# Late rows from the turned rows, last projection from the accumulator copy, group 0 loaded alone, last expert tile by tile

## The chip, the cores and the metric

The kernel runs on one core of a Trainium2 chip. The metric is device time in microseconds of one execution; lower is better. Matrix products and transposes run on TensorE (PE), most elementwise work on VectorE (DVE) and ScalarE (ACT), and GpSimd (POOL) does some elementwise work and issues the DMAs whose rows are addressed by indices. The sync engine (SP) issues nearly all other DMAs from one queue, in program order.

## What is computed

One transformer-like layer on x of shape (2, 1024, 256), cut to what matters:

```python
cond = layernorm(((gelu(x @ Wsoma) * gate(x)) @ Wout))         # block a
q, k, v = split(cond @ Wqkv)                                     # 16 heads of 16
Kmat = exp(-(|k|^2 + |q|^2 - 2 k.q) * r_sigma)                   # no softmax
x1 = x + (Kmat @ v) @ Wproj + bproj
z = relu(x1 @ down_w[p] + down_b[p])                             # adapter of profile p
xf = layernorm(x1 + z @ up_w[p] + up_b[p]) * ln_g[p] + ln_b[p]
w, e = top_k(softmax(xf @ w_router), 2)                          # 8 experts, 512 slots each
out = x1 + scatter_add(w * (gelu(xf[slots] @ w1[e]) @ w2[e])) + bias
```

## The kernel before

The program has three stages that follow each other.

**Block a** makes q, k, v. Its products q and k are split into a high and a low part (`split_ok` counts them, u = 0 to 7: batch, q or k, half of the columns) and SP stores them to DRAM (`q_parts`, `k_parts`, L277), and after each batch the squared norms (`norm_parts`, L283). Group 0 and group 1 of the attention get their operands back from DRAM with `load_operands` (16 DMAs for a group, L621 and L624), which SP issues at u = 4, after the store of that unit.

**Block bc** is attention. It runs over 8 groups of 4 heads (groups 0 to 3 are batch 0), in each over two halves of 512 queries, in each over 8 tiles of keys and 2 pairs of heads: 256 units, 32 for a group, 16 for a piece (one half of a group). For unit n, TensorE makes the scores of unit n + 3 (L1061), does a side step if there is one for n, and after every second unit adds probabilities by values into one accumulator bank (L1071); ScalarE takes the exponential of each unit (L1014). At the end of a piece VectorE copies the accumulator to `ost` (`evacuate`, L848), and SP stores it with 4 DMAs into `oT` (`store_half`, L716), where the head dimension is on the partitions as the projection needs it. VectorE starts with this block only after all stores of block a have landed (`nstored`).

The rows are handled in 4 chunks of 512. The side steps of chunk c (a fixed table, `AT` and `side`) are `proj` (L1099), `t1` (x1 turned, L1084), `z` (L1109), `y` (L1115), `t2` (normed rows turned, L1084), `lg` (router logits, L1126) and `pre` (counts of earlier rows per expert, L1133 and L1134). Chunks 0 and 1 are done between units 144 and 236, the first half of chunk 2 from unit 244. VectorE follows in the order of its own code: at unit n it first does the side step, and the evacuation of a finished piece stands at n % 16 == 1. What is left of chunk 2 (c2) and all of chunk 3 (c3) comes after the last unit, in the order `late`. This stretch is called the tail here. VectorE does in it `norm` (statistics, inverse root, normed rows), `choose` (top 2), `slots` and `gate_weights`; POOL makes the rows to dispatch out of the normed rows (`rows`, two operations of 128x1024, L803 and L805) and then issues the 8 scattering DMAs of a chunk (`dispatch`, L814).

**Block d** is the expert stage: 8 experts of 512 slots. Weights and activations are split into a high part (ScalarE) and a low part (VectorE). `turn` transposes the rows (L1350), `x_high` and `x_low` split them (L1296, L1240), `hidden(e, f)` is one of 8 hidden tiles (L1368), whose gelu and high part are ScalarE's (L1303, L1309) and whose low part is VectorE's (L1260), and `y_step(e, f)` adds tile f into all four row tiles of the output (L1377, L1379). The result of a row tile is weighted (L1327, L1273) and added to DRAM by one indirect DMA of POOL (L1229).

## Time and profile before

| what | value |
|---|---|
| median of 3 runs | 701.27 us (700.69 to 702.18) |
| the profiled execution | 703.61 us, span 701.8 us |
| TensorE busy | 615.2 us (88%) |
| ScalarE busy | 436.5 us (62%) |
| VectorE busy | 275.2 us (39%) |
| GpSimd busy | 144.2 us (21%) |
| mean granted clock of TensorE | 0.933 of 2.4 GHz |

The span is what the trace covers, from the first to the last event; the time of the execution is a little longer. All places below are microseconds from the span's start. A share of busy time is a mean over three stages with different limits, so the stages are read one by one.

### The profile page before, as it was taken

To read this page: it belongs to the slowest core of one execution; us is meant where nothing else is said; L and a number is where in the kernel's file an instruction comes from. 1 tells how busy PE (TensorE), PEld (TensorE's weight loads), DVE (VectorE), ACT (ScalarE), POOL (GpSimd) and SP (SyncE) were. 2 spreads that over 40 slices of the span, in tenths; PEclk is the share of its full clock that TensorE was granted. 3 is DMA by queue.
4 is the path that set the end of the run, shared out by engine and by line. 5 is a ranking of instruction groups with operands and counts; after the bars stand their busy time and mean duration, and the time that the engine had idled before them with its cause. 6 is when DMAs were issued, how large, how long until landed. Compare 5 with 4: busy or idle time off the path is not lost. (4 is left out here: it accounts for less than half of the span.)

```text
span 701.8 us, 8587 instructions
## 1 busy us (share of the span) xinstructions
PE 615.2 (88%) x3168; PEld 338.6 (48%) x3168; DVE 275.2 (39%) x628; ACT 436.5 (62%) x553; POOL 144.2 (21%) x126
## 2 busy tenths in 40 slices
PE   5999889969999999899999996830699999999992
PEld 1444566532222222333333342620488888888881
DVE  3299947420000000024214224453256555655531
ACT  2244244549999999679778873310467776767651
POOL 5300000001050000012050250375103313330233
PEclk9999999989999999999999998655599999999997
DMA  8250004895587293407090021310866553651222
GB/s 282 91 189 0 0 1 179 188 129 206 138 163 108 68 157 58 58 11 100 1 200 8 9 78 48 124 37 16 214 121 177 142 160 64 177 143 39 30 31 30
DMA packets 44027, 69.77 MB, mean 99 GB/s; under 512 B 7117, under 2 KB 32881, under 8 KB 43986
## 3 DMA queue, kind: packets, MB, share of 16 engines
q1 hardware_dynamic: 34306, 55.34, 32.6%
q0 software_dynamic: 9680, 13.89, 10.5%
q8 instruction: 25, 0.41, 0.3%
q14 instruction: 16, 0.13, 0.1%
HBM read 42.49 MB, written 26.35 MB: 98 GB/s over the span
## 5 line engine op out<-in xcount | busy, mean ns | idle before, releaser
L1014 ACT ACTIVATE probs<-ps_bc 128x1024 f32<-128x1024 f32 x256 | 239.9, 1284 | 41.0 <-PE ps_bc L1061 41.0
L1071 PE MATMUL ps_bc<-probs,vals 128*32 128x512 f32 x1024 | 139.0, 615 | 5.3 <-DVE ost L848 5.1
L1061 PE MATMUL ps_bc<-operands 52*128 52x512 f32 x512 | 114.4, 491 | 5.8 <-DMA operands<-norm_parts 5.4
L1061 PEld LDWEIGHTS ps_bc<-operands 52*128 52x128 f32 x512 | 46.5, 189 | 136.4 <-ACT probs L1014 113.6
L1229 POOL DMA_INDIRECT out_rows<-ye,tok x32 | 52.4, 1636 | 145.6 <-DVE ye L1273 138.3
L1260 DVE TENSOR_TENSOR hp<-stage,hp 128x512 fp32r<-128x512 f32 x64 | 44.3, 693 | 80.2 <-ACT hp L1309 80.2
L1303 ACT ACTIVATE stage<-ps_h 128x512 f32<-128x512 f32 x64 | 38.2, 598 | 53.1 <-PE ps_h L1368 53.0
L848 DVE COPY ost<-ps_bc 128x512 f32<-128x512 f32 x16 | 11.0, 689 | 124.1 <-PE ps_bc L1071 100.5
L1368 PE MATMUL ps_h<-xp,operands 128*128 128x512 f32 x192 | 52.1, 414 | 2.4 <-DVE xp L1240 2.4
L1368 PE MATMUL ps_h<-xp,w1p 128*128 128x512 f32 x192 | 49.0, 394 | 0.0
L1377 PE MATMUL ps_y<-w2p,hp 128*128 128x512 f32 x128 | 46.4, 397 | 0.8 <-DVE hp L1260 0.8
L1377 PE MATMUL ps_y<-operands,hp 128*128 128x512 f32 x128 | 46.3, 396 | 0.0
L814 POOL DMA_INDIRECT slot_rows<-drow,sloti x32 | 33.6, 1048 | 57.2 <-DVE sloti L960 35.9
L1309 ACT ACTIVATE hp<-stage 128x512 fp32r<-128x512 f32 x64 | 40.5, 632 | 5.4
L1368 PEld LDWEIGHTS ps_h<-xp,operands 128*128 128x128 f32 x192 | 36.2, 199 | 10.7 <-DVE xp L1240 2.8
L1071 PEld LDWEIGHTS ps_bc<-probs,vals 128*32 128x32 f32 x1024 | 20.3, 108 | 42.8 <-issue 31.8
L1368 PEld LDWEIGHTS ps_h<-xp,w1p 128*128 128x128 f32 x192 | 34.1, 188 | 6.8
L1379 PE MATMUL ps_y<-w2p,hp 128*128 128x256 f32 x128 | 36.0, 281 | 0.0
L1379 PE MATMUL ps_y<-operands,hp 128*128 128x256 f32 x128 | 36.0, 281 | 0.0
L796 POOL TENSOR_TENSOR xu<-xr,rowp 128x1024 f32<-128x1024 f32 x4 | 9.5, 2382 | 117.8 <-DVE xr L854 117.8
L526 PE MATMUL ps_a<-modT,wqkv_sb 128*128 128x512 f32 x64 | 28.1, 594 | 0.2 <-ACT modT L456 0.2
L773 POOL MEMSET before<- 128x128 f32 x1 | 0.2, 204 | 135.6 <-DMA norm_parts<-nparts 135.6
(179 smaller groups left out, 803.0 us busy)
## 6 DMA issues: line engine op xcount, KB each, us to landing
raw<-in_w SPq DMA_DIRECT2D x8, 1024.0 KB, 8.0
probs<-in_w SPq DMA_DIRECT2D x8, 1024.0 KB, 6.2
operands<-q_parts SPq DMA_DIRECT2D x48, 128.0 KB
operands<-k_parts SPq DMA_DIRECT2D x48, 128.0 KB
slot_rows<-xin POOLq DMA_DIRECT2D x8, 520.0 KB, 7.5
xin<-slot_rows SPq DMA_DIRECT2D x8, 520.0 KB, 4.4
q_parts<-xT_sb SPq DMA_DIRECT2D x4, 1024.0 KB, 4.7
k_parts<-somaT SPq DMA_DIRECT2D x4, 1024.0 KB, 12.7
```

The costliest lines, as they stand in the source:

```text
L526: last = nc.tensor.matmul(buf(o)[:, hs], lhsT(k), rhs(k, half), start=(k == 0), stop=(k == ks - 1))
L814: pool.indirect_dma_start(g.slots_dram, bass.IndirectOffsetOnAxis(ap=sloti[:, k, t:t + 1], axis=0), drow[:, t, :], None, bounds_check=NE * ...
L1014: a(probs[:, t2 % 3, 2 * pair:2 * pair + 2, :].rearrange("p a t -> p (a t)"), sc[n % 3], ACT.Exp).then_inc(exped, 1)
L1061: last = nc.tensor.matmul(sc[n % 3][:, 512 * a:512 * a + 512], qa[i][64 * a:64 * a + KQ, pair, t * P:(t + 1) * P], ka[i][64 * a:64 * a + K ...
L1071: last = nc.tensor.matmul(ps[32 * h:32 * h + 32, ACC, :], vals[:, grp, t, HD * h:HD * h + 32], probs[:, t2 % 3, h, :], start=(t == 0), sto ...
L1229: pool.indirect_dma_start(g.out, bass.IndirectOffsetOnAxis(ap=tok[i][:, t:t + 1], axis=0), ye[i][:, t, :], None, bounds_check=NROWS - 1, o ...
L1260: v.tensor_tensor(hp[:, 1, f, :], stage[:, n % 4, :], hp[:, 0, f, :].bitcast(F32), ALU.subtract).then_inc(hlo, 1)
L1303: a(stage[:, n % 4, :], ps_h[:, n % 2, :], ACT.Gelu_apprx_tanh).then_inc(gel, 1)
L1309: a(hp[:, 0, f, :], stage[:, n % 4, :], ACT.Copy).then_inc(hhi, 1)
L1368: last = nc.tensor.matmul(ps_h[:, n % 2, :], w1p[e % 2][:, u, k, f * P:(f + 1) * P], xp[e % 2][:, w, k * CAP:(k + 1) * CAP], start=(m == 0 ...
L1377: nc.tensor.matmul(ps_y[:, t, :], hp[:, 0, f, t * P:(t + 1) * P], both, start=(f == 0), stop=(f == FT - 1), skip_group_check=True)
L1379: return nc.tensor.matmul(ps_y[:, t, 0:E], hp[:, 1, f, t * P:(t + 1) * P], w2p[i][:, f, 0, :], start=False, stop=(f == FT - 1), skip_group ...
```

## The change

Six edits. (1) SP loads the operands of group 0 at u = 3 and those of group 1 at u = 5, before there is a store of u = 4; `wgT` moves in SBUF so that the memory written by the attention holds nothing still being stored. (2) In the loop over groups SP stores the accumulator copies first and then loads the operands of group + 2. (3) VectorE evacuates a piece at n % 16 == 0, ahead of a side step of the same unit. (4) The last projection (c3) takes the last group's second half from the accumulator copy `ost` itself, with a weight tile `wblk` that has the 16 rows of each head at the copy's partitions, and everything else from `oT` while the copy is made. (5) For c2 and c3 the rows to dispatch are turned back from `xfT` by TensorE (step `rw`) and copied by ScalarE (`turned_back`), and POOL's `rows` for them is gone; `norm(c3)` comes before `slots(c2)`, the low part of w1 before `choose(c3)`, and the low part of w2 goes to block d. (6) In block d the split of the rows is done by halves (k), and the last expert makes its output row tile by row tile after all hidden tiles.

```diff
+    wgT = sbuf(s, "wgT", [P, CT, N])
...
-    wgT = sbuf(s, "wgT", [P, CT, N])
...
-            if u == 4:
+            if u == 3:
                 for i in range(4):
                     sp.wait_ge(stored[i], 16)
                 sp.wait_ge(nstored, 16 * 4)
-                for grp in range(2):
-                    load_operands(sp, g, grp, g.loaded[grp])
+                load_operands(sp, g, 0, g.loaded[0])
+            if u == 5:
+                load_operands(sp, g, 1, g.loaded[1])
...
+    wblk = sbuf(s, "wproj_blocks", [P, E])
...
-    late = (two("proj", c3) + two("t2", c2) + two("t1", c3) + one("lg", c2) + one("z", c3) + two("y", c3) + one("pre", c2)
-            + two("t2", c3) + one("lg", c3) + one("pre", c3))
+    late = (two("proj", c3) + two("t2", c2) + two("t1", c3) + one("lg", c2) + one("z", c3) + two("rw", c2) + two("y", c3)
+            + one("pre", c2) + two("t2", c3) + one("lg", c3) + two("rw", c3) + one("pre", c3))
...
+            store_half(sp, grp, 0)
+            if grp < NG - 1:
+                store_half(sp, grp, 1)
             if grp + 2 < NG:
                 sp.wait_ge(pv, 2 * BT * (grp + 1))
                 load_operands(sp, g, grp + 2, loaded[grp % 2])
             if grp in (1, 2):
                 load_expert_half(sp, g, 0, grp - 1)
-            if grp == 6:
-                store_x1(sp, 0)
-            if grp == NG - 1:
-                store_half(sp, grp, 0)
-                store_x1(sp, 1)
-                store_x1(sp, 2)
-                store_half(sp, grp, 1)
-            else:
-                for half in range(2):
-                    store_half(sp, grp, half)
+            if grp >= NG - 2:
+                store_x1(sp, grp - (NG - 2))
+        store_x1(sp, 2)
         sp.wait_ge(pv, UNITS // PAIRS)
...
+        for h in range(HG):
+            row = (3 * HG + h) * HD
+            pool.dma_start(wblk[32 * h:32 * h + HD, :], g.Wproj[row:row + HD, :]).then_inc(wp_ok, 16)
...
         def dispatch(c):
-            pool.wait_ge(biased, c + 1)
+            if c < EARLY:
+                pool.wait_ge(biased, c + 1)
+            else:
+                pool.wait_ge(rw_ok, 2 * (c - EARLY + 1))
             pool.wait_ge(slot_ok, c + 1)
             pool.wait_ge(gw_ok, c + 1)
             for t in range(c * TC, (c + 1) * TC):
@@ -822,7 +827,6 @@
         for c in range(EARLY, CH):
             with_up_bias(c)
         for c in range(EARLY, CH):
-            rows(c)
             dispatch(c)
...
-            if n % PIECE == 1 and n > PIECE:
+            if n % PIECE == 0 and n:
                 evacuate(n // PIECE - 1)
...
             summed(c3, j)
+        norm(c3)
         slots(c2)
         gate_weights(c2)
-        norm(c3)
+        dve.wait_ge(g.whi, 1)
+        v.tensor_tensor(g.w1p0[:, 1, :, :], g.raw1[0][:, :, :], g.w1p0[:, 0, :, :].bitcast(F32), ALU.subtract).then_inc(g.wlo, 1)
         choose(c3)
         slots(c3)
         gate_weights(c3)
-        dve.wait_ge(g.whi, 1)
-        v.tensor_tensor(g.w1p0[:, 1, :, :], g.raw1[0][:, :, :], g.w1p0[:, 0, :, :].bitcast(F32), ALU.subtract)
-        v.tensor_tensor(g.w2p0[:, :, 1, :], g.raw2[0][:, :, :], g.w2p0[:, :, 0, :].bitcast(F32),
-                        ALU.subtract).then_inc(g.wlo, 1)
...
         def normed_turned(c):
             b = c * TC // BT
-            act.wait_ge(full, step["lg", c - 1, 0] + 1)
+            act.wait_ge(full, step["rw" if c > EARLY else "lg", c - 1, c - EARLY] + 1)
...
+        def turned_back(c):
+            for i in range(2):
+                o = ("rw", c, i)
+                act.wait_ge(full, step[o] + 1)
+                a(drow[:, t2l(c, i), 0:E], bank(o).rearrange("p (t e) -> p t e", e=E), ACT.Copy).then_inc(rw_ok, 1)
+
...
         a(zT[:, :], bank(o), ACT.Relu, bias=bd[:, c3 * TC // BT:c3 * TC // BT + 1]).then_inc(z_ok, 1)
+        turned_back(c2)
         act.wait_ge(g.wl[0], 32)
         a(g.w1p0[:, 0, :, :], g.raw1[0][:, :, :], ACT.Copy)
         a(g.w2p0[:, :, 0, :], g.raw2[0][:, :, :], ACT.Copy).then_inc(g.whi, 1)
         normed(c3)
         normed_turned(c3)
         soft(c3)
+        turned_back(c3)
...
+            elif st == "rw":
+                pe.wait_ge(t2_ok, CT * (c + 1))
+                for j in range(2):
+                    for k in range(CT):
+                        t = 2 * i + j
+                        last = nc.tensor.transpose(dst[:, (j * CT + k) * P:(j * CT + k + 1) * P], xfT[:, k, t * P:(t + 1) * P],
+                                                   ident[:, :])
+                last.then_inc(full, 1)
...
+        def last_projection():
+
+            b, half = B - 1, HG * HD
+            pe.wait_ge(ost_out[0][1], 64 * (NG // 2))
+            pe.wait_ge(ost_out[1][1], 64 * (NG // 2 - 1))
+            pe.wait_ge(wp_ok, 16 * HG)
+            dst = lambda t: bank(("proj", c3, t // 2))[:, t % 2 * E:(t % 2 + 1) * E]
+            ts = lambda t: slice((BT - TC + t) * P, (BT - TC + t + 1) * P)
+            for t in range(TC):
+                nc.tensor.matmul(dst(t), oT[:, b * CT, ts(t)], g.wproj_sb[:, 0, :], start=(t % 2 == 0), stop=False,
+                                 skip_group_check=True)
+                nc.tensor.matmul(dst(t), oT[0:half, b * CT + 1, ts(t)], g.wproj_sb[0:half, 1, :], start=False, stop=False,
+                                 skip_group_check=True)
+            pe.wait_ge(evac, 2 * NG)
+            for t in range(TC):
+                last = nc.tensor.matmul(dst(t), ost[1][:, ts(t)], wblk[:, :], start=False, stop=True, skip_group_check=True)
+                if t % 2:
+                    last.then_inc(full, 1)
         pe.wait_ge(g.ones_ok, 16 * 4 * 2)
         pe.wait_ge(g.val_ok, 2 * B)
@@ -1145,8 +1182,8 @@
                 routing(side[n])
             if n % PAIRS == PAIRS - 1:
                 values(n // PAIRS)
-        pe.wait_ge(evac, 2 * NG)
-        for o in late:
+        last_projection()
+        for o in late[2:]:
...
+                else:
+                    sp.wait_ge(g.wlo, 2)
...
-                dve.wait_ge(xhi, e + 1)
-                v.tensor_tensor(xp[e % 2][:, 1, :], ps_t[:, :], xp[e % 2][:, 0, :].bitcast(F32),
-                                ALU.subtract).then_inc(xlo, 1)
+                for k in range(CT):
+                    ks = slice(k * CAP, (k + 1) * CAP)
+                    dve.wait_ge(xhi, CT * e + k + 1)
+                    v.tensor_tensor(xp[e % 2][:, 1, ks], ps_t[:, ks], xp[e % 2][:, 0, ks].bitcast(F32),
+                                    ALU.subtract).then_inc(xlo, 1)
...
             x_low(0)
+            v.tensor_tensor(w2p[0][:, :, 1, :], raw2[0][:, :, :], w2p[0][:, :, 0, :].bitcast(F32), ALU.subtract).then_inc(g.wlo, 1)
...
             def x_high(e):
-                act.wait_ge(tr, e + 1)
-                a(xp[e % 2][:, 0, :], ps_t[:, :], ACT.Copy).then_inc(xhi, 1)
+                for k in range(CT):
+                    ks = slice(k * CAP, (k + 1) * CAP)
+                    act.wait_ge(tr, CT * e + k + 1)
+                    a(xp[e % 2][:, 0, ks], ps_t[:, ks], ACT.Copy).then_inc(xhi, 1)
...
                 for k in range(CT):
                     for t in range(ST):
                         last = nc.tensor.transpose(ps_t[:, k * CAP + t * P:k * CAP + (t + 1) * P],
                                                    xin[e % 2][:, t, k * P:(k + 1) * P], g.ident[:, :])
-                last.then_inc(tr, 1)
+                    last.then_inc(tr, 1)
             def hidden(e, f):
                 n = e * FT + f
-                if f == 0:
-                    pe.wait_ge(xlo, e + 1)
...
                 for k in range(CT):
+                    if f == 0:
+                        pe.wait_ge(xlo, CT * e + k + 1)
                     for u, w in ((0, 0), (0, 1), (1, 0)):
...
-                if e and f % 2 == 0:
+                if e == 0:
+                    pe.wait_ge(g.wlo, 2)
+                elif f % 2 == 0:
                     pe.wait_ge(plo, pieces_of(e) + 4 + f // 2 + 1)
...
+                    elif e == NE - 1:
+                        pass
...
             e = NE - 1
-            y_ready(e, FT - 2)
-            y_ready(e, FT - 1)
             for t in range(ST):
-                y_tile(e, FT - 2, t)
-                y_tile(e, FT - 1, t).then_inc(yp, 1)
+                pe.wait_ge(yc, ST * (e - 1) + t + 1)
+                for f in range(FT):
+                    if t == 0:
+                        y_ready(e, f)
+                    last = y_tile(e, f, t)
+                last.then_inc(yp, 1)
```

What this does to the order of instructions is shown at three places. The first is TensorE's queue after the last unit. Before, the rows from the last accumulation on (L1071) are:

```order
347 L1071 MATMUL ps_bc<-probs,vals 32x512 x4
348 L1099 MATMUL ps_bc<-wproj_sb,oT 128x256 x8
349 L1084 MATMUL ps_bc<-ident,y 128x128 x8
350 L1084 MATMUL ps_bc<-ident,xr 128x128 x8
351 L1126 MATMUL ps_bc<-wr,xfT 128x8 x8
352 L1109 MATMUL ps_bc<-x1T,wd 128x512 x2
353 L1115 MATMUL ps_bc<-wu,zT 128x256 x4
354 L1133 MATMUL ps_bc<-chosen,before 128x32
```

In the changed program the same place, from the end of the part of the projection that reads `oT` (8 products, of which the last is the first row here):

```order
355 L1165 MATMUL ps_bc<-wproj_sb,oT 128x256
356 L1169 MATMUL ps_bc<-wproj_blocks,ost 128x256 x4
357 L1094 MATMUL ps_bc<-ident,y 128x128 x8
358 L1094 MATMUL ps_bc<-ident,xr 128x128 x8
359 L1136 MATMUL ps_bc<-wr,xfT 128x8 x8
360 L1119 MATMUL ps_bc<-x1T,wd 128x512 x2
361 L1144 MATMUL ps_bc<-ident,xfT 128x128 x8
362 L1125 MATMUL ps_bc<-wu,zT 128x256 x4
363 L1151 MATMUL ps_bc<-chosen,before 128x32
```

The projection has grown from 8 to 12 products, and 8 transposes (L1144) stand between `z` and `y`. The second place is VectorE's queue in the tail, around the gate weights of c2. Before:

```order
209 L938 RECIPROCAL zz<-zz 128x4
210 L939 COPY drow<-zz 128x4
211 L940 TENSOR_TENSOR drow<-ex,zz 128x4
212 L886 BN_STATS stats_c<-y 128x6 x4
213 L889 BN_AGGR mv_c<-stats_c 128x2 x4
```

In the changed program, around the same gate weights:

```order
224 L942 RECIPROCAL zz<-zz 128x4
225 L943 COPY drow<-zz 128x4
226 L944 TENSOR_TENSOR drow<-ex,zz 128x4
227 L999 TENSOR_TENSOR operands<-raw_0,operands 128x2048
228 L918 COPY lg<-ps_bc 128x32
```

The statistics of c3 have moved ahead of `slots(c2)`, and the subtraction for w1 (L999) stands before the logits of c3. The third place is SP's queue at groups 3 to 5. Before, a group's 16 loads stand ahead of the 8 stores to `oT`:

```order
89 L621 DMA operands<-q_parts 16x2x1024 x3
90 L621 DMA operands<-k_parts 16x2x1024 x3
91 L624 DMA operands<-norm_parts 2x2x1024 x2
92 L716 DMA oT<-ost 16x512 x8
93 L621 DMA operands<-q_parts 16x2x1024 x3
```

In the changed program the stores of that group stand ahead of the loads:

```order
84 L1196 DMA raw_0<-in_w 128x8x256
85 L718 DMA oT<-ost 16x512 x8
86 L622 DMA operands<-q_parts 16x2x1024 x3
87 L622 DMA operands<-k_parts 16x2x1024 x3
88 L625 DMA operands<-norm_parts 2x2x1024 x2
```

The four stores of a group's first half wait there only for that half's copy, and no longer for the group's last accumulation.

## Rows read from the trace of the kernel before

**Rows 1.** Stretches: length, then PE, PEld, DVE, ACT, POOL busy, PEclk, DMA share, GB/s.
```profile
432.00:496.00 64.00, 23.28 (x97) 18.54 (x94) 29.80 (x123) 10.91 (x15) 29.57 (x21) 0.57 0.20 66
496.00:684.00 188.00, 185.63 (x937) 156.69 (x937) 101.30 (x187) 124.86 (x219) 48.40 (x29) 0.97 0.51 118
```
**Rows 2.** Timeline, first group: start, us, engine, line, operation, count, idle before and releaser.
```profile
151.78 1.65 PE L1061 MATMUL ps_bc<-operands 52*128 52x512 f32 x6 [5.39 <-DMA operands<-norm_parts]
...
163.78 36.78 ACT L1014 ACTIVATE probs<-ps_bc 128x1024 f32<-128x1024 f32 x40
...
171.49 0.69 DVE L848 COPY ost<-ps_bc 128x512 f32<-128x512 f32 x1 [23.65 <-DMA norm_parts<-nparts]
...
172.24 1.07 PE L1071 MATMUL ps_bc<-probs,vals 128*32 128x512 f32 x8 [0.47 <-DVE ost L848]
```
**Rows 3.** Timeline of SP's issues after group 3.
```profile
273.66 1.24 SPq L621 DMA_DIRECT2D operands<-q_parts  x3
...
280.28 5.86 SPq L716 DMA_DIRECT2D oT<-ost  x8
```
**Rows 4.** Timeline around unit 144.
```profile
290.74 3.56 PE L1099 MATMUL ps_bc<-wproj_sb,oT 128*128 128x256 f32 x8 [2.05 <-DMA oT<-ost]
...
294.82 1.02 ACT L1014 ACTIVATE probs<-ps_bc 128x1024 f32<-128x1024 f32 x1 [4.43 <-PE ps_bc L1061]
...
297.22 2.85 ACT L1014 ACTIVATE probs<-ps_bc 128x1024 f32<-128x1024 f32 x3 [1.38 <-PE ps_bc L1061]
...
298.76 1.99 PE L1099 MATMUL ps_bc<-wproj_sb,oT 128*128 128x256 f32 x8
```
**Rows 5.** Timeline, ScalarE at unit 176, and after a side step without an evacuation.
```profile
335.15 2.85 ACT L1014 ACTIVATE probs<-ps_bc 128x1024 f32<-128x1024 f32 x3 [1.54 <-PE ps_bc L1061]
...
381.09 11.19 ACT L1014 ACTIVATE probs<-ps_bc 128x1024 f32<-128x1024 f32 x12 [0.40 <-PE ps_bc L1061]
```
**Rows 6.** Timeline of TensorE in the tail.
```profile
437.01 5.72 PE L1099 MATMUL ps_bc<-wproj_sb,oT 128*128 128x256 f32 x16 [4.78 <-DMA oT<-ost]
...
449.98 3.75 PE L1115 MATMUL ps_bc<-wu,zT 128*128 128x256 f32 x8 [0.87 <-ACT zT L1046]
```
**Rows 7.** Timeline of VectorE: chunk 1's cast, then the tail.
```profile
398.84 0.17 DVE L925 CAST ixf<-ix 128x8 f32<-128x8 uint32 x1
...
437.27 0.73 DVE L897 TENSOR_SCALAR y<-y,mv_c,sd_c 128x256 f32<-128x256 f32 x2
...
442.76 0.69 DVE L854 TENSOR_TENSOR xr<-ps_bc,xr 128x512 f32<-128x512 f32 x1 [1.28 <-PE ps_bc L1099]
...
454.46 0.77 DVE L950 TENSOR_TENSOR base<-ps_bc,base 128x8 f32<-128x8 f32 x4
...
457.07 1.40 DVE L886 BATCH_NORM_STATS2 stats_c<-y 128x6 f32<-128x256 f32 x4
...
471.19 1.72 DVE L925 CAST ixf<-ix 128x8 f32<-128x8 uint32 x1
```
**Rows 8.** Timeline of POOL: rows of c3, the first and the last dispatch of c3.
```profile
470.54 2.34 POOL L805 TENSOR_TENSOR drow<-drow,rowp 128x1024 f32<-128x1024 f32 x1
...
478.25 2.19 POOL L814 DMA_INDIRECT slot_rows<-drow,sloti  x1 [5.38 <-DVE drow L940]
...
489.34 0.97 POOL L814 DMA_INDIRECT slot_rows<-drow,sloti  x1 [0.30 <-issue]
```
**Rows 9.** Timeline at the start of block d.
```profile
495.78 1.94 PE L1350 MATMUL ps_t<-ident,xin 128*128 128x128 f32 x8 [21.14 <-PEq L145]
...
500.09 8.53 PE L1368 MATMUL ps_h<-xp,operands 128*128 128x512 f32 x24 [2.37 <-DVE xp L1240]
```
**Rows 10.** Timeline of the end.
```profile
686.33 0.47 PE L1377 MATMUL ps_y<-w2p,hp 128*128 128x512 f32 x1 [0.82 <-DVE hp L1260]
...
689.31 1.55 POOL L1229 DMA_INDIRECT out_rows<-ye,tok  x1 [11.48 <-DVE ye L1273]
...
694.88 1.55 POOL L1229 DMA_INDIRECT out_rows<-ye,tok  x1 [0.30 <-issue]
```

11 lines of the change are left out of this document (6 added, 5 removed).

## The prediction

> **What bounds the kernel now.** I read the page's slices first, then the busy time by stretches, then the timeline of each stretch around the edits, asking at each place which wait ends last. Three things are to be seen.
>
> In the attention, ScalarE's exponentials set the pace where no side step disturbs them: 40 units in 36.78 us without a pause, 0.92 us each [rows 2]. From unit 144 on ScalarE waits for scores after every side step: 0.40 us at best, 1.54 us where an evacuation falls on the same unit [rows 5], and at unit 144 4.43 and then 1.38 us [rows 4]. Such a pause moves everything behind it.
>
> The stretch from 432 to 496 has no engine over half busy (TensorE 23.28 of 64 us) and a mean granted clock of 0.57, so mostly the 1.2 GHz level [rows 1]. It is one chain: projection, x1, adapter, norm, logits, slots, dispatch, reload. The expert stage is TensorE's: 185.63 of 188 us at a clock of 0.97 [rows 1]. In there only its two ends can give anything: the start, where TensorE waits for the split of the rows [rows 9], and the end, where four indirect DMAs of POOL follow each other [rows 10].
>
> **Group 0 alone, first (edit 1).** TensorE starts the attention at 151.78, after 5.39 us of waiting for operands [rows 2]. Without the loads of group 1 and the store of u = 4 in the way it starts earlier by something between 0 and 5.4 us; I take 2.7. But the first copy out of the accumulator is held by something else: VectorE waits until 171.49 for the norm stores of block a, and TensorE waits 0.47 us for that copy before it goes on at 172.24 [rows 2]. Scores run three units ahead and ScalarE had just enough of them to go on. The same bytes still have to pass the DMA engines before those stores land, in another order, so I leave 171.5 where it is. A group that starts 2.7 us earlier then stands still that much longer before 172.24. The accumulation after that copy frees scores 21 and its successors, ScalarE is there some 0.3 us early, and 0.2 us is what I count. Ends: 1.5 us lost if the norm stores land later, 5.4 us won if they move as far as the start.
>
> **Stores before loads, evacuation before the side step (edits 2 and 3).** At unit 144 the projection waits 2.05 us for a store into oT [rows 4]. SP had issued the 16 loads of group 5 from 273.66 and only at 280.28 the 8 stores, which took it 5.86 us [rows 3]. In the new order the first half's four stores wait for a copy that is ready half a group earlier, some 14.7 us, so this wait goes. The projection took 3.56 us right after the wait and 1.99 us for the same 8 instructions at unit 148 [rows 4]; with no wait ahead of it I expect 1.99. Together 2.05 + 1.57 = 3.6 us of ScalarE's 4.43. Then 1.38 falls to 0.40: 1.0 us. The evacuation coincides with a side step also at units 176, 192 and 224; at 176 the pause is 1.54 against 0.40 [rows 5], so about 1.05 us each, 3.1 in all. Sum 7.7 us. Bounds: 3 us if only the wait and the slow projection count and the rest turns into other pauses, 8.5 if nothing is left of any of them. What now waits behind the stores are the loads, by the 2.9 us that four stores take to issue [rows 3]; they have a whole group, 32 x 0.92 = 29 us, and 6.6 us of it are their own issue, so they stay hidden.
>
> **The tail (edits 4 and 5).** Times are on the axis of before. TensorE waits 4.78 us for the last store and starts the projection at 437.01 (so the accumulation ended at 432.2), 16 instructions in 5.72 us [rows 6]. Now 16 instructions (oT part) start at 432.2, at 1.99 for 8 [rows 4] until 436.2, and 8 more until 438.2; the copy is ready at 433.1, hidden. VectorE is free of norm(c2) at 438.0 [rows 7]. So both additions for x1 end at about 439.4 instead of 443.45 [rows 7]: 4.05 us. The steps lg and z move with it. Then the 8 transposes of rw stand ahead of y. Eight such transposes take 1.94 us at the 1.2 GHz level [rows 9]; TensorE waited 0.87 us there for ScalarE anyway [rows 6]. Net cost 1.1 us, so y comes 3.0 us earlier. At this clock y keeps its 3.75 us [rows 6]. After y VectorE no longer does slots and gates of c2 first, which was 457.07 - 454.46 = 2.6 us [rows 7]: norm(c3) starts 5.6 us earlier, at 451.5.
>
> From there two queues run to the dispatch of c3. On VectorE the cast to ixf took 1.72 us in c3 and 0.17 us in chunk 1 [rows 7]. The slow one ends at 472.91, POOL's addition for the rows at 472.88 [rows 8]. That addition is gone, so 1.55 us more: gates of c3 would let POOL start at 478.25 - 7.15 = 471.1. On POOL the dispatch of c2 now begins only after norm(c3) (5 us), slots and gates of c2 (2.6) and the handover (0.9): 460.0. Eight DMAs at 0.97 + 0.30 [rows 8] are 10.2 us, and the subtraction for w1 falls on the first of them, which costs 2.19 - 0.97 = 1.2 us as it did for c3 [rows 8]. POOL is free at 471.4, which is later than 471.1 and decides: 6.85 us earlier than 478.25. The 8 DMAs of c3 took 12.06 us from 478.25 to 490.31 with both subtractions beside them [rows 8], and take 9.9 us without: 2.1 us. Sum of the tail 8.9 us. The high copies of w1 and w2 on ScalarE, turned_back and the low part of w1 lie in waits (norm(c3) and the 8 us around it). Bounds: 5 and 11.5.
>
> The Trainium skill (SBUF — State Buffer, Who interferes with whom) says that VectorE and GpSimd take turns on a shared port pair for whole instructions, a cast among those that want it; the trace agrees with the two ends 0.03 us apart. The same section holds that a tensor_tensor leaves the writing of descriptors alone; the row of 2.19 us under such a subtraction speaks against it here. By the page the dispatch of c3 would wait for VectorE, 0.3 us sooner, and the total would be 677.9.
>
> **Block d (edit 6 and the moved subtraction).** From the start of the turn (495.78) to the first hidden tile (500.09) it is 4.31 us [rows 9]: turn, copy, subtraction. With halves the first product needs half of each, 2.15 us, plus about 0.2 for the fixed part of an instruction. The second half follows faster than three products at the low clock use it up. Gain 1.95 us. The low part of w2, some 2.3 us on VectorE, fits before the first hidden tile reaches it; the weights of expert 2 wait for it and are needed a whole expert later. Bounds 1.0 and 2.1.
>
> At the end TensorE waits 0.82 us for the last hidden tile [rows 10]. With seven tiles' products ahead (7 x 0.35 = 2.5 us) that wait is covered. Before, row tile 0 was done at 687.3 and its DMA started at 689.31, 2.0 us later; tile 3 was done at 689.4, and its DMA started at 694.88 since the four follow each other by 1.86 [rows 10]. Now a row tile is done every 2.8 us, so the queue is empty when tile 3 comes: 689.4 - 0.82 + 2.0 = 690.6, 4.3 us earlier. Bounds: 3 us if ScalarE cannot keep up with hidden tiles back to back, and 5.
>
> **Sum.** 0.2 + 7.7 + 8.9 + 1.95 + 4.3 = 23.05 us. The profiled execution took 703.61 us with a span of 701.8, 2.3 us over the median of the runs, and would take 680.6. Off the median of 701.27: 678.2 us, 3.3% less. Its own range, from the bounds taken together without all at one end, is 675 to 681.5.
>
> **Rivals.**
> (a) The start counts: the norm stores land earlier with the group-0 loads ahead, and the 5.39 us of waiting shows up by half. For it: the wait is real. Against: the bytes ahead of those stores are the same. 675.5 us.
> (b) The clock stays at 2.4 GHz in the tail, since TensorE no longer pauses at 432. Then y takes half of 3.75 and the transposes half of 1.94: 2.8 us less, 675.4 us. For it: the slow projection of 5.72 us followed a pause of 4.78 [rows 6]. Against: before, y ran slow although TensorE had worked since 437. The Trainium skill (TensorE: Matmul & The Clock Gate, What's actually happening) has the throttled state as the default that activity releases, which speaks for (b).
> (c) The clock falls earlier in the tail, z runs at the low level too (2 us) and POOL's first dispatches are stretched more: the tail gives 5 us, 682.1 us. For it: POOL decides by only 0.3 us in my working, so each of its delays counts.
> (d) The pauses at units 144 to 224 turn into others, as TensorE was nearly always busy there: edits 2 and 3 give 3 us, 682.9 us.
> (e) Slower: the loads of the next group, now behind stores that wait for the evacuation, come late. They have about 29 - 6.6 - 2.9 = 19 us for landing. Each of six groups would have to be late by 4 us beyond that, so land 23 us after the last issue, before the gain is eaten; at 5 us each it would be 708 us. Nothing waits for operands of later groups in what I read.
>
> **Chances.** The likeliest case 0.64, (a) 0.08, (b) 0.08, (c) 0.12, (d) 0.05, (e) 0.03. From 673 to 685 all but (e) and the far ends of the others is covered. 0.2% (1.4 us) is about what a measurement of this kernel can tell from no change. Faster 0.95, within it 0.02 (most of the terms failing at once), slower 0.03.
>
> **What the changed profile would show.** TensorE starts the attention near 149, VectorE's first copy is still at about 171.5 behind the norm stores, with a longer wait of TensorE for it. No wait for oT at unit 144, pauses of ScalarE of about 0.5 at 176, 192 and 224. From the last accumulation to the first xin load about 50 instead of 59 us, casts of 0.17 us, dispatches of c2 and c3 back to back. The first hidden tile 2.35 us after the turn starts. The last four indirect DMAs apart by 2.8 us. I am wrong if the first copy has moved with the start, if y or z has another length than above, or if ScalarE's pauses come back elsewhere.

## The result

The changed kernel takes 678.27 us (median of 4 runs, 676.21 to 681.56) beside 700.98 us for the kernel before: ratio 0.9693, 95% interval 0.963 to 0.9756. The forecast was 678.2 us. In a later series the same kernel took 673.95 us beside 700.08 us, ratio 0.9633 (0.9585 to 0.9681). So the size of the gain is 3.1 to 3.7%, and below it is read stage by stage from profiled executions, since single runs of one kernel lie up to 9 us apart.

The profiled execution of the changed kernel took 679.65 us, with a span of 677.9 us against 701.8: 23.9 us less. The first piece is the start of the attention (timeline: start, us, engine, line, operation, count, idle before and releaser).

```profile
146.70 0.96 PE L1071 MATMUL ps_bc<-operands 52*128 52x512 f32 x6 [1.56 <-DVE vals L434]
...
169.69 0.69 DVE L852 COPY ost<-ps_bc 128x512 f32<-128x512 f32 x1 [23.09 <-DMA norm_parts<-nparts]
...
170.44 1.93 PE L1081 MATMUL ps_bc<-probs,vals 128*32 128x512 f32 x8 [4.03 <-DVE ost L852]
...
173.14 1.94 ACT L1016 ACTIVATE probs<-ps_bc 128x1024 f32<-128x1024 f32 x2 [4.53 <-PE ps_bc L1071]
```

The start moved from 151.78 [rows 2] to 146.70, and what it won stands again at the first copy: TensorE waits 4.03 us for it instead of 0.47, ScalarE 4.53 us instead of none. The three scores that TensorE runs ahead were used up in this wait: the copy ended at 170.38, and ScalarE went on only 2.76 us later, after the next accumulation and scores, where before it never paused. The clock was at its lower level behind the wait, as the same 8 accumulations show (1.93 us instead of 1.07) and the row of this stretch (its columns: window, us, busy PE, PEld, DVE, ACT, POOL with counts, granted clock, DMA share, GB/s):

```profile
169.00:178.00 9.00, 7.56 (x36) 1.85 (x36) 0.69 (x1) 3.79 (x5) 4.42 (x27) 0.62 0.39 58
```

Unit 144 and the evacuations, which answer to [rows 4, 5]:

```profile
289.08 1.99 PE L1109 MATMUL ps_bc<-wproj_sb,oT 128*128 128x256 f32 x8
...
291.55 1.02 ACT L1016 ACTIVATE probs<-ps_bc 128x1024 f32<-128x1024 f32 x1 [0.71 <-PE ps_bc L1071]
292.98 2.85 ACT L1016 ACTIVATE probs<-ps_bc 128x1024 f32<-128x1024 f32 x3 [0.40 <-PE ps_bc L1071]
...
329.75 2.85 ACT L1016 ACTIVATE probs<-ps_bc 128x1024 f32<-128x1024 f32 x3 [0.40 <-PE ps_bc L1071]
```

No wait for oT, the projection in 1.99 us, and 4.43, 1.38 and 1.54 have become 0.71, 0.40 and 0.40. The tail, which begins where the last accumulation ends (426.11), TensorE first ([rows 6]), then VectorE and POOL ([rows 7, 8]), then SP:

```profile
426.11 0.70 PE L1163 MATMUL ps_bc<-wproj_sb,oT 128*128 128x256 f32 x2
...
431.13 1.99 PE L1169 MATMUL ps_bc<-wproj_blocks,ost 128*128 128x256 f32 x8
...
439.86 1.97 PE L1125 MATMUL ps_bc<-wu,zT 128*128 128x256 f32 x8
...
451.16 3.55 PE L1136 MATMUL ps_bc<-wr,xfT 128*128 128x8 f32 x16 [0.96 <-ACT xfT L1034]
...
433.16 0.69 DVE L858 TENSOR_TENSOR xr<-ps_bc,xr 128x512 f32<-128x512 f32 x1 [0.17 <-PE ps_bc L1169]
...
456.24 0.17 DVE L929 CAST ixf<-ix 128x8 f32<-128x8 uint32 x1
...
451.12 2.19 POOL L819 DMA_INDIRECT slot_rows<-drow,sloti  x1 [14.82 <-DVE drow L944]
...
462.55 0.97 POOL L819 DMA_INDIRECT slot_rows<-drow,sloti  x1 [0.31 <-issue]
...
471.48 0.97 POOL L819 DMA_INDIRECT slot_rows<-drow,sloti  x1 [0.30 <-issue]
...
473.70 4.87 SPq L1203 DMA_DIRECT2D xin<-slot_rows  x2
```

The part of the projection that reads `oT` (16 instructions) takes 5.02 us, from 426.11 to 431.13. The two casts take 0.17 us, and POOL issues c2 and c3 without a pause but its own 0.30 us; VectorE's gates of c3 end at 460.97, so POOL decides. What was not in the sum is y: 1.97 us, not 3.75. The granted clock in two stretches says at which level, full until y is done and half behind it:

```profile
434.00:446.00 12.00, 7.95 (x48) 6.21 (x48) 6.52 (x37) 7.57 (x10) 2.30 (x1) 1.00 0.13 44
446.00:486.00 40.00, 15.44 (x56) 13.17 (x57) 14.94 (x65) 8.18 (x13) 19.01 (x17) 0.50 0.29 67
```

Start of block d and the last four row tiles ([rows 9, 10]):

```profile
478.24 1.94 PE L1394 MATMUL ps_t<-ident,xin 128*128 128x128 f32 x8 [20.10 <-PEq L145]
480.83 8.59 PE L1412 MATMUL ps_h<-xp,operands 128*128 128x512 f32 x24 [0.65 <-DVE xp L1281]
...
662.74 1.54 POOL L1268 DMA_INDIRECT out_rows<-ye,tok  x1 [3.69 <-DVE ye L1314]
665.32 1.55 POOL L1268 DMA_INDIRECT out_rows<-ye,tok  x1 [1.04 <-DVE ye L1314]
668.15 1.54 POOL L1268 DMA_INDIRECT out_rows<-ye,tok  x1 [1.28 <-DVE ye L1314]
670.97 1.55 POOL L1268 DMA_INDIRECT out_rows<-ye,tok  x1 [1.28 <-DVE ye L1314]
```

The first product comes 2.59 us after the turn (4.31 before), and the DMAs are 2.58, 2.83 and 2.82 us apart.

**The span by stages.** The stages end at: ScalarE's norms of block a start; the first projection of unit 144 has its turn; the last accumulation has ended; SP issues the first xin load; turn of expert 0; turn of expert 1; end of the span. All in us, one profiled execution each. "Low" gives where the clock was low in the third or fourth stage.

| kernel | to norms | to unit 144 | to last acc. | tail | to turn 0 | to turn 1 | to the end | low |
|---|---|---|---|---|---|---|---|---|
| before | 142.86 | 145.83 | 143.54 | 59.34 | 4.21 | 21.13 | 184.9 | 291, 339, 434, 448 on |
| changed | 141.62 | 147.46 | 137.03 | 47.59 | 4.54 | 19.44 | 180.2 | 333, 391, 446 on |
| control (the same) | 139.54 | 145.70 | 134.06 | 49.05 | 4.53 | 18.24 | 180.3 | 431, 441 on |
| edit 1 undone | 142.96 | 144.26 | 135.54 | 49.04 | 4.54 | 18.23 | 180.1 | 332, 434, 445 on |
| group 1 at u = 7 | 139.61 | 143.51 | 135.54 | 47.59 | 4.54 | 19.23 | 180.2 | 329, 438 on |
| edit 3 undone | 143.05 | 140.99 | 138.36 | 49.04 | 4.54 | 18.42 | 180.2 | 434, 445 on |
| last projection undone | 142.22 | 145.66 | 135.63 | 51.37 | 4.54 | 19.22 | 180.1 | 389, 426, 447 on |
| rows on GpSimd | 142.58 | 145.88 | 135.51 | 53.25 | 4.53 | 18.46 | 180.4 | 389, 444 on |
| last expert stepwise | 143.48 | 141.08 | 135.57 | 47.61 | 4.54 | 19.20 | 184.8 | 330, 439 on |
| edits 2, 3 alone | 142.02 | 146.94 | 135.64 | 59.21 | 4.21 | 20.81 | 184.9 | 334, 429, 440, 450 on |

From before to changed the stages give 1.24, -1.63, 6.51, 11.75, -0.33, 1.69 and 4.7 us, together 23.9. A stretch of low clock in the third stage costs 1.5 us: none in the control (134.06), one in six kernels with edits 2 and 3 (135.51 to 135.64), two in the changed kernel (137.03). Each of them begins right behind a step `lg`; the last section has the rows.

### The profile page after: what moved, and what is told of

Read it like the earlier page. It is cut to its first block and busy times, and to the rows that moved or that the text cites. A ratio compares the mean times of both kernels' runs of the same rounds, so it can differ in the third digit from the quotient of the medians.

```text
span 677.9 us, 8664 instructions
## 1 busy us (share of the span) xinstructions
PE 615.9 (91%) x3192; PEld 337.6 (50%) x3192; DVE 271.4 (40%) x636; ACT 439.3 (65%) x565; POOL 136.4 (20%) x127
## 5 line engine op out<-in xcount | busy, mean ns | idle before, releaser
L1081 PE MATMUL ps_bc<-probs,vals 128*32 128x512 f32 x1024 | 141.6, 626 | 4.9 <-DVE ost L852 4.7
L1071 PE MATMUL ps_bc<-operands 52*128 52x512 f32 x512 | 114.5, 494 | 2.6 <-DVE vals L434 1.6
L1071 PEld LDWEIGHTS ps_bc<-operands 52*128 52x128 f32 x512 | 46.5, 190 | 133.9 <-ACT probs L1016 114.3
L527 PE MATMUL ps_a<-modT,wqkv_sb 128*128 128x512 f32 x64 | 28.1, 594 | 0.2 <-ACT modT L457 0.2
L1394 PE MATMUL ps_t<-ident,xin 128*128 128x128 f32 x64 | 9.2, 291 | 20.1 <-PEq L145 20.1
```

The source lines that it names most:

```text
L527: last = nc.tensor.matmul(buf(o)[:, hs], lhsT(k), rhs(k, half), start=(k == 0), stop=(k == ks - 1))
L1071: last = nc.tensor.matmul(sc[n % 3][:, 512 * a:512 * a + 512], qa[i][64 * a:64 * a + KQ, pair, t * P:(t + 1) * P], ka[i][64 * a:64 * a + K ...
L1081: last = nc.tensor.matmul(ps[32 * h:32 * h + 32, ACC, :], vals[:, grp, t, HD * h:HD * h + 32], probs[:, t2 % 3, h, :], start=(t == 0), sto ...
```

## The experiments

**Edit 1.**

```diff
-            if u == 3:
+            if u == 4:
                 ...
-                load_operands(sp, g, 0, g.loaded[0])
-            if u == 5:
-                load_operands(sp, g, 1, g.loaded[1])
+                for grp in range(2):
+                    load_operands(sp, g, grp, g.loaded[grp])
```

> The changed kernel itself, as the measure for the runs beside it. Both theories expect 678 us, a ratio to the kernel before of 0.967 to 0.971, the first copy out of the accumulator at about 169.7 and 47.5 us from the last accumulation to the first xin load.

> The changed kernel with edit 1 undone: SP loads the operands of both groups behind the store of u = 4, as before. Theory A (loading group 0 first starts the attention 5 us earlier, but VectorE's first copy waits for the norm stores all the same, so TensorE stands 4.03 us, ScalarE idles 4.53 us and TensorE's granted clock falls to its lower level right after): the attention starts near 151, the wait for the first copy is about 0.5 us, ScalarE has no pause near 170, and the kernel is 1 to 2 us faster than the changed kernel, 676.7 us. Rival B (my prediction's term: the early start is worth 0.2 us): 678.5 us, no faster than the changed kernel.

The control: 673.95 us, ratio 0.9633 (0.9585 to 0.9681), 4 us under the 678 expected, and a tail of 49.05 us, as the clock was low from 431.1 to 434.5 in it; without such a stretch 47.6 came again in two other kernels. Edit 1 undone: 676.53 us, ratio 0.9675 (0.9622 to 0.9728). Theory A expected it to be faster, and it is not: by the intervals it is not told apart from the control, which is rival B. Its rows were as expected (start 150.95, wait for the first copy 0.99 us, no pause of ScalarE above 0.34 us there), but from the norms to unit 144 it needs 144.26 us, and the six kernels with edit 1 as in the change need 140.99 to 147.46, mean 144.5 (the three without it 144.26 to 146.94, mean 145.7). The stage follows the time from the norms to the first copy, which waits for the norm stores: with edit 1 it is 141.0 to 141.1 us where that time was 23.0 to 24.0, 145.7 to 145.9 at 26.6 to 27.5, and 147.5 at 28.1. Edit 1 undone had 144.26 at 27.2, so where the stores land that late, edit 1 costs about 1.5 us; when they land early it wins, as in this profile (edit 3 undone, 24.0 us):

```profile
167.75 1.06 PE L1081 MATMUL ps_bc<-probs,vals 128*32 128x512 f32 x8 [1.16 <-DVE ost L852]
```

So the 1.6 us lost in the first profile was that execution's, not the edit's mean price. With three profiles without edit 1, two of them of kernels that differ in more than this edit, that price stays open.

**Group 1 behind the norm stores.** The same kernel as the change but for one number.

```diff
-            if u == 5:
+            if u == 7:
                 load_operands(sp, g, 1, g.loaded[1])
```

> The changed kernel with group 1 loaded at u = 7, behind the norm stores, in place of u = 5. Theory A (the first copy is held by the norm stores, and these by the transfers of group 1's 16 loads ahead of them in the queue): the first copy moves from 169.7 to about 162, TensorE and ScalarE do not pause, group 1's operands land well before their first use 29 us after the start, and the kernel is 5 us faster than the changed kernel, 673 us. Rival B (the norm stores wait for block a's own work or for their own issue): the first copy stays within 1 us of 169.7 and the time is 678 us. Rival C: group 1's operands land late, ScalarE then pauses near 176, and the gain is under 2 us.

672.61 us, ratio 0.9628 (0.9581 to 0.9675), no different from the control by this measure. The first half of theory A holds in the trace: the first copy no longer waits for a store, but for the accumulation, and TensorE does not stand.

```profile
162.47 0.69 DVE L852 COPY ost<-ps_bc 128x512 f32<-128x512 f32 x1 [17.88 <-PE ps_bc L1081]
```

In all five kernels with this edit (those further down too) the copy starts 22.8 to 22.9 us after the norms start; with the loads of group 1 ahead of the stores it was 23.0 to 28.1. What that wins goes again in part or whole 43 us later, at the first unit of group 2 (the stage to unit 144 is 143.51 us here and 145.70 in the control):

```profile
179.61 10.09 SPq L718 DMA_DIRECT2D oT<-ost  x8
189.74 1.51 SPq L622 DMA_DIRECT2D operands<-q_parts  x3
...
205.29 0.50 PE L1071 MATMUL ps_bc<-operands 52*128 52x512 f32 x2 [2.22 <-DMA operands<-norm_parts]
...
208.24 1.94 ACT L1016 ACTIVATE probs<-ps_bc 128x1024 f32<-128x1024 f32 x2 [1.39 <-PE ps_bc L1071]
```

SP issues the 8 stores of group 0 first (edit 2), which takes it 10.09 us, and the loads of group 2 land 2.22 us after TensorE wants them. A stretch of low clock follows (206.0 to 209.4), and the pauses of ScalarE there come to 2.7 us. In the four later kernels with this edit the wait is 3.4, 3.8, 3.8 and 6.2 us, and the stage to unit 144 takes 145.8, 146.1, 145.9 and 148.7 us: nothing is left of the gain. It shows in the changed kernel's own order too where the attention began well: 0.4 us with edit 3 undone and 1.6 us with the last expert stepwise. In the control, where the first copy had already cost TensorE 3.83 us, it is zero. That is rival (e) of the prediction in one group of six: the start and group 2 are two waits in a row, and removing the first leads into the second. Loads of group 2 alone ahead of the stores of group 0 would be the next thing to run; that was not tried.

**Edit 3.**

```diff
-            if n % PIECE == 0 and n:
+            if n % PIECE == 1 and n > PIECE:
                 evacuate(n // PIECE - 1)
```

> The changed kernel with edit 3 undone: VectorE evacuates a piece at n % 16 == 1, behind a side step of the same unit. Theory A: the pauses of ScalarE at units 144, 176, 192 and 224 go back from 0.40 to about 1.4 us each, 4.1 us in all, 682.4 us. Rival B (the pauses come back elsewhere, as TensorE is nearly always busy there): one or two of them do, under 1.5 us in all, 679.5 us at most.

679.29 us, ratio 0.9705 (0.9658 to 0.9753) beside 0.9633 for the control. The pauses are back at all four places and nowhere else:

```profile
288.96 2.85 ACT L1016 ACTIVATE probs<-ps_bc 128x1024 f32<-128x1024 f32 x3 [1.42 <-PE ps_bc L1071]
...
326.89 2.86 ACT L1016 ACTIVATE probs<-ps_bc 128x1024 f32<-128x1024 f32 x3 [1.55 <-PE ps_bc L1071]
...
346.15 2.85 ACT L1016 ACTIVATE probs<-ps_bc 128x1024 f32<-128x1024 f32 x3 [1.42 <-PE ps_bc L1071]
...
384.07 1.94 ACT L1016 ACTIVATE probs<-ps_bc 128x1024 f32<-128x1024 f32 x2 [1.53 <-PE ps_bc L1071]
```

Neither this execution nor the control's has low clock in the third stage: 138.36 - 134.06 = 4.3 us for edit 3, where the prediction had 4.1. Theory A. Edit 2 was not run alone; 143.54 - 138.36 = 5.2 us, less the 1.5 of the low stretch at 339 in the kernel before, leaves 3.7 for it, by which the pause at unit 144 fell.

**Edits 2 and 3 alone, on the kernel before.**

```diff
+            store_half(sp, grp, 0)
+            if grp < NG - 1:
+                store_half(sp, grp, 1)
             if grp + 2 < NG:
...
-            if n % PIECE == 1 and n > PIECE:
+            if n % PIECE == 0 and n:
                 evacuate(n // PIECE - 1)
```

> The kernel before with edits 2 and 3 alone (stores before loads, evacuation at n % 16 == 0). Theory A (my prediction's term): ScalarE's pauses at unit 144 and 176, 192, 224 fall to 0.40 to 0.71 us, the attention from the first copy to the last accumulation is 7.7 us shorter, 693.3 us, ratio 0.989. Theory B (rival d: pauses turn into others): 3 us, ratio 0.996. Its tail is that of the kernel before: if the 4.78 us wait for the last store brings the low clock to y, y takes 3.75 us again; if that was chance, y takes about 2 us and the stretch from the last accumulation to the first xin load is near 56.5 instead of 59.3 us.

692.08 us beside 700.34, ratio 0.9874 (0.9847 to 0.9901): 8.8 us, 6.9 to 10.7 by the interval, where 7.7 was the term; rival (d) with 3 us is out. The pauses at units 144, 145, 176 and 192 are 0.72, 0.40, 0.41 and 0.41 us. The tail is 59.21 us, and y takes 3.75 us again:

```profile
429.37 5.37 PE L1098 MATMUL ps_bc<-wproj_sb,oT 128*128 128x256 f32 x16 [4.78 <-DMA oT<-ost]
...
442.35 3.75 PE L1114 MATMUL ps_bc<-wu,zT 128*128 128x256 f32 x8 [0.87 <-ACT zT L1045]
```

**The last projection undone.**

```diff
         store_x1(sp, 2)
+        store_half(sp, NG - 1, 1)
...
-        last_projection()
-        for o in late[2:]:
+        pe.wait_ge(evac, 2 * NG)
+        for o in late:
             routing(o)
```

> The changed kernel with the last projection as before: the last half goes through DRAM-side stores into oT, and TensorE waits for them. In the changed kernel 47.5 us lie between the end of the last accumulation and the first xin load, and TensorE's clock stays at 2.4 GHz until y is done. Theory A (the clock stayed up because TensorE no longer stands for 4.8 us there): the wait of 4.8 us is back, the clock falls to its lower level within the projection or right after it, 8 instructions of y take 3.75 instead of 1.97 us, and the stretch is at least 6.5 us longer, 54 us or more; the kernel is at 682 to 685 us. Theory B (the clock has nothing to do with this wait): the stretch is only the 4.05 us of x1 longer, 51.6 us, and y stays at 1.97 us; 680 us.

677.59 us, ratio 0.967 (0.9626 to 0.9714), not told apart from the control. The tail is 51.37 us, 3.8 more than 47.59: theory B. The wait came back, the clock was low from 426.2 to 433.0, and yet y ran at the full level:

```profile
428.30 6.01 PE L1110 MATMUL ps_bc<-wproj_sb,oT 128*128 128x256 f32 x16 [4.79 <-DMA oT<-ost]
...
441.05 1.97 PE L1126 MATMUL ps_bc<-wu,zT 128*128 128x256 f32 x8
```

**The rows back on GpSimd.**

```diff
-    late = (... one("z", c3) + two("rw", c2) + two("y", c3) + one("pre", c2)
-            + two("t2", c3) + one("lg", c3) + two("rw", c3) + one("pre", c3))
+    late = (... one("z", c3) + two("y", c3) + one("pre", c2)
+            + two("t2", c3) + one("lg", c3) + one("pre", c3))
...
         for c in range(EARLY, CH):
+            rows(c)
             dispatch(c)
```

> The changed kernel with the rows of c2 and c3 made by GpSimd again (two operations of 128x1024 for a chunk), without the rw transposes. Theory A (GpSimd sets the dispatch of c3, by a queue with no room in it): the two operations of 2.4 us each stand between the dispatches of c2 and c3, the first of c3 starts 4 to 5 us later, and the stretch from the last accumulation to the first xin load is 51.5 to 53 us instead of 47.5. Theory B (GpSimd has slack before c3): under 1.5 us longer. In both, y comes about 1 us earlier without the transposes, and VectorE's cast of c3 is slow (over 1 us) only if a GpSimd addition runs beside it.

681.06 us, ratio 0.9714 (0.9669 to 0.9759); the tail is 53.25 us, 5.7 more, a little over theory A. POOL's queue has no gap in which the two additions could lie:

```profile
459.48 0.97 POOL L816 DMA_INDIRECT slot_rows<-drow,sloti  x1 [0.30 <-issue]
460.46 2.36 POOL L805 TENSOR_TENSOR drow<-y,rowp 128x1024 f32<-128x1024 f32 x1
462.90 2.34 POOL L807 TENSOR_TENSOR drow<-drow,rowp 128x1024 f32<-128x1024 f32 x1
466.02 1.00 POOL L816 DMA_INDIRECT slot_rows<-drow,sloti  x1 [0.78 <-POOL drow L807]
```

VectorE's cast of c3 is at 454.44, with no addition beside it, and takes 0.17 us. Here too y runs at the full level (1.97 us).

**The last expert stepwise.**

```diff
-                    elif e == NE - 1:
-                        pass
...
-            for t in range(ST):
-                pe.wait_ge(yc, ST * (e - 1) + t + 1)
-                for f in range(FT):
+            y_ready(e, FT - 2)
+            y_ready(e, FT - 1)
...
+                y_tile(e, FT - 2, t)
+                y_tile(e, FT - 1, t).then_inc(yp, 1)
```

> The changed kernel with the last expert as before: its output row tiles are all finished by the last hidden tile. Theory A: the last four indirect DMAs follow each other 1.86 us apart again, the last one starts about 4.3 us later against TensorE's last product, and from the first hidden tile of block d to the end of the span it is 4 us longer. Theory B (the end is set by TensorE's work alone): less than 1.5 us longer. The time of the kernel is 4 us over that of the changed kernel by A.

678.31 us, ratio 0.9688 (0.9649 to 0.9728). From the second turn to the end it is 184.8 instead of 180.2 us: 4.6, theory A. The DMAs stand 1.85 us apart, 663.86, 665.71, 667.56 and 669.41.

**TensorE kept busy.** All four rest on group 1 at u = 7.

```diff
+        def keep_busy(b, count):
+            for _ in range(count):
+                nc.tensor.matmul(ps[:, b, 0:E], ost[1][:, 896:1024], wblk[:, :], start=True, stop=True)
...
+        keep_busy(7, 46)
...
+            for _ in range(16):
+                nc.tensor.matmul(ps_h[:, 0, :], w1p[0][:, 0, 0, 0:P], w1p[0][:, 0, 0, 0:CAP], start=True, stop=True)
             turn(0)
```

> The kernel with group 1 loaded after the norm stores, and 62 products without use that fill most of the 20 us in which TensorE waits for the rows of block d (46 of 128x256 after the last step of the tail, 16 of 128x512 ahead of the turn). They change no result. Theory A (the clock at the start of block d is low because TensorE stood idle): the clock is at 2.4 GHz when the turn starts, its 8 transposes take 1.04 instead of 1.94 us, the hidden tiles run at the higher level from the start, and the kernel is 4 to 5.5 us faster than without these products, 667.5 us against 672.6. Theory B (the low level there has another cause): no gain, 672 to 673 us. Rival C (the products end late or stand in the way): the turn starts later than 4.9 us after the issue of the first xin load, and the gain is lost.

678.97 us, ratio 0.9696 (0.9652 to 0.974): rival C. A product of float32 is two instructions in the trace, so 46 are 92, and they end at 475.9, where the turn could have started 4.54 us after the xin load of 468.68. The mechanism of theory A is there all the same:

```profile
452.90 23.00 PE L1187 MATMUL ps_bc<-wproj_blocks,ost 128*128 128x256 f32 x92
476.19 3.90 PE L1450 MATMUL ps_h<-operands 128*128 128x512 f32 x16 [0.30 <-PEq L145]
479.93 1.03 PE L1399 MATMUL ps_t<-ident,xin 128*128 128x128 f32 x8
482.03 5.85 PE L1417 MATMUL ps_h<-xp,operands 128*128 128x512 f32 x24 [1.07 <-DVE xp L1286]
```

The next one has fewer of them.

```diff
-        keep_busy(7, 46)
+        keep_busy(7, 26)
...
-            for _ in range(16):
+            for _ in range(8):
```

> The kernel with group 1 loaded after the norm stores, and products without use that end before the rows of block d are there: 26 of 128x256 (52 instructions) after the last step of the tail, 8 of 128x512 ahead of the turn. They change no result. Theory A (the clock is low at the start of block d because TensorE stood idle, and the last run lost only by products that ended 9 us late): the turn starts 4.5 to 5 us after the issue of the first xin load as without them, its 8 transposes take 1.04 us, the first 24 hidden products 5.8 instead of 8.4 us, and the ratio to the kernel before is 0.956, about 4.5 us less than without these products. Theory B (products there bring no gain even when they end in time): 0.963.

674.45 us, ratio 0.9615 (0.9585 to 0.9645). TensorE stood 6.16 us between the two sets. The 8 products ahead of the turn started 4.54 us after the load, where the turn could have started, and ran at the lower level in 3.75 us, so the turn started 8.1 us after the load. The first 24 hidden products took 5.94 us, so theory A has their level right, but what they win goes into the late turn, and the ratio is theory B's.

To that one the next adds:

```diff
-    late = (... two("rw", c2) + two("y", c3) + one("pre", c2) + two("t2", c3) ...
+    late = (... two("rw", c2) + one("pre", c2) + two("y", c3) + two("t2", c3) ...
...
+        slots(c2)
+        gate_weights(c2)
         for j in range(2):
             summed(c3, j)
         norm(c3)
-        slots(c2)
-        gate_weights(c2)
...
             routing(o)
+            if o == ("y", c3, 1):
+                keep_busy(5, 12)
```

> As the last one, and besides 12 such products of 128x256 while TensorE waits for norm(c3), and slots and gates of c2 ahead of the y additions of c3, with pre(c2) ahead of y(c3). Theory A (GpSimd's queue sets the dispatch of c3, which it can leave only if it starts on c2 earlier; with that the 3 us which transposes and logits of c3 lose at the lower clock count): dispatches of c2 start near y(c3), 8 us earlier than 25 us after the last accumulation; the logits of c3 take 1.9 instead of 3.55 us; from the last accumulation to the first xin load it is 44.5 instead of 47.5 us, and the ratio is 0.952. Theory B (VectorE's own chain, now 1.2 us longer ahead of y, takes it all back): 47 us or more, ratio 0.956.

674.76 us, ratio 0.9606 (0.9572 to 0.9641), with a tail of 48.45 us: theory B for the tail, and a ratio above both theories'. Dispatch of c2 began 17.7 us after the last accumulation and not 25.0, so POOL was free and waited 8.5 us for the gates of c3; the longer chain of VectorE decided, and the logits of c3 took 3.55 us all the same, as the clock fell at 447.0 while 2.7 us of waiting followed the products.

The last has only `keep_busy(7, 34)` and nothing ahead of the turn.

```diff
-        keep_busy(7, 26)
+        keep_busy(7, 34)
...
-            for _ in range(8):
-                nc.tensor.matmul(ps_h[:, 0, :], w1p[0][:, 0, 0, 0:P], w1p[0][:, 0, 0, 0:CAP], start=True, stop=True)
```

> The kernel with group 1 loaded after the norm stores, with 34 products of 128x256 without use (68 instructions) after the last step of the tail and none ahead of the turn. They change no result. They should end about 2 us after the issue of the first xin load and so 2 us before the turn, where the last kernels stood idle for 6 us and then ran 8 products at the lower clock ahead of the turn. Theory A (what TensorE did just before decides the clock of the first hidden tiles): the turn takes 1.04 us and starts 4.5 us after the issue of the xin load; from its start to the next turn it is 16.2 to 16.5 us instead of 18.2 to 19.2, and the ratio to the kernel before is 0.959, against 0.963 without these products. Theory B (the clock falls again in the pause left, or the products delay the turn): 18 us or more, or a turn later than 5 us, and 0.963 or more.

672.68 us beside 698.45, ratio 0.963 (0.9588 to 0.9673).

```profile
458.35 17.69 PE L1187 MATMUL ps_bc<-wproj_blocks,ost 128*128 128x256 f32 x68
478.63 1.07 PE L1399 MATMUL ps_t<-ident,xin 128*128 128x128 f32 x8 [2.60 <-PEq L145]
480.77 7.39 PE L1417 MATMUL ps_h<-xp,operands 128*128 128x512 f32 x24 [1.07 <-DVE xp L1286]
```

The turn is in time (4.54 us after the load) and at the full level, but the clock fell from 481.0 to 484.4 under the first hidden tiles, and from turn to turn it is 17.8 us, where theory A had 16.2 to 16.5 and the kernels without such products have 18.2 to 19.4. The ratio is theory B's 0.963: no gain that the runs can tell. This execution also lost more than any other at group 2, 6.2 us.

## Why the prediction was right, and where it was not

The total is met by the first result, by terms of which two were off in opposite directions; the control of the same kernel, 673.95 us, lies under the prediction's own range of 675 to 681.5. One of its signs of being wrong is there too: y has another length.

- **Edit 1, +0.2 us.** The stage went from 145.83 to 147.46 in the profile, 1.6 us lost, and over executions it lies between 141.0 and 147.5. The step that failed is "ScalarE had just enough of them to go on": the sum took the start as 2.7 us earlier and let ScalarE lose nothing by it, but the start moved 5.1 us, ScalarE used up its scores, stood 4.53 us, and began again only 2.76 us behind the copy. And "I leave 171.5 where it is" holds only as a mean: the copy came 23.0 to 28.1 us after the norms.
- **Edits 2 and 3, 7.7 us.** Right in mechanism and size: the pauses fell by 3.7 + 1.0 at unit 144 and by 1.0 to 1.1 at the other three; 4.3 of it is edit 3 by its own experiment, and 8.8 (6.9 to 10.7) both together by theirs. The profile of the changed kernel shows 6.5 because the clock was low in one stretch more, not counting the one at unit 144 that the term includes. What failed is "they stay hidden" of the loads: four stores were put at 2.9 us, but the 8 ahead of group 2's loads took 9.3 to 11.0, and the margin there is about nothing.
- **The tail, 8.9 us, measured 11.75.** The mechanism of x1 is right (no wait for the store), its size is not: both additions end 7.74 us after the last accumulation (433.85 - 426.11) and ended 11.23 after it before, so 3.5 us and not 4.05, since the 16 instructions of the oT part took 5.02 us and not twice the 1.99 of 8. The 3.8 us of the projection undone has a projection of 6.01 us in it, against 5.72 in the kernel before.

  What made up for it is rival (b): y 1.97 instead of 3.75 us, the transposes 1.04 instead of 1.94, 2.7 us, and z 1.96 instead of 2.47. Rival (b)'s reason, the pause of 4.8 us, is not what the rows show next to y. In the kernel before the low level of y begins at 448.0, in the one with edits 2 and 3 alone at 439.6, both about 1 us behind the logits of c2. In six profiles with edits 4 and 5 in place a low stretch begins at the same step, but it is over when or soon after y starts, so y takes 1.89 us in five of them and 2.24 in one.

  Why it lasted longer in the two is open: they have the pause before the projection and lack the transposes between z and y. The runs with only one of the two, the projection undone and the rows on GpSimd, had no low stretch at the logits of c2, so their fast y tells neither.

  The dispatch decided by POOL is as forecast: the gates of c3, with 0.87 us of handover, were there 0.7 us before POOL came to them (0.3 forecast), and the tail was 5.7 us longer with the additions back. The Trainium skill (SBUF — State Buffer, Who interferes with whom) lets descriptors go on beside a tensor_tensor; in the changed kernel the DMA under the subtraction took 2.19 us, and where the subtraction moved to 446.82 it was the sixth DMA, at 447.83, that took 2.12; here the measurement decides against it.
- **Start of block d, 1.95 us, measured 1.72**, as the first product came 2.59 us after the turn's start and not 2.35: the halves took 0.4 us more than half of 4.31, where 0.2 was put down. With edits 2 and 3 alone it is 4.31 us as before (488.02 to 492.33). The turn starts 0.33 us later after the xin load than before, which no term had.
- **The end, 4.3 us, measured 4.6 to 4.7.** Row tiles 2.82 us apart at the end, as worked out.

The signs of the two misses, about -1.8 and +2.8, and the chance of how many low stretches an execution has make the agreement to 0.1 us partly luck, as the control 4 us below shows; the range of 673 to 685 says what was known.

## What to carry to other kernels

When a start is moved earlier, look for the next thing that does not move with it, and then for the one behind that: here the first copy (norm stores), and with it freed the operands of group 2. Put a wait that lies between two stages into a table of stages over several executions before giving an edit a price; the profile of one execution had edit 1 as a loss of 1.6 us that the experiment did not bear out. A queue such as POOL's that has no gap turns each operation taken out of it into time, and each put in. And before a slow instruction is put down to a wait further up, look at what stands just ahead of the place where the clock fell: here it was the same step in 18 of 21 cases.
